# A graph network's adjacency matrix: one-hots with the edge blocks innermost, a matrix laid out by groups of five slots, and an earlier build

**Profile.** How to read it: one execution, slowest core, us unless ns; L and a number is a source line. 1 busy time by engine, 2 the same in 40 slices (tenths; PEclk the granted TensorE clock), 3 DMA queues, 4 the chain that set the end, 5 groups by cost and what they waited for, 6 DMA issues and landing times.

```text
span 1646.4 us, 31457 instructions
## 1 busy us (share of the span) xinstructions
PE 1183.1 (72%) x9933; PEld 954.7 (58%) x9933; DVE 1076.0 (65%) x2630; ACT 426.9 (26%) x1175; POOL 778.7 (47%) x780
## 2 busy tenths in 40 slices
PE   0057679957878777787656777676776707998998
PEld 0046669845656555565434555454554507998988
DVE  7699963557676776767626776767677666474332
ACT  0599963232121121212123111212112100001111
POOL 4300000017777777777556777777777751000000
PEclk9999999968998989889857999999999958998999
DMA  5700003003333333333222333333333341000000
GB/s 130 231 16 1 1 14 146 13 30 90 94 96 101 101 98 100 92 101 101 86 52 75 102 101 100 89 102 101 102 101 96 91 141 33 1 2 1 1 7 25
DMA packets 61818, 121.96 MB, mean 74 GB/s; under 512 B 18228, under 2 KB 34085, under 8 KB 61221
## 3 DMA queue, kind: packets, MB, share of 16 engines
q1 hardware_dynamic: 36558, 79.11, 14.6%
q0 software_dynamic: 25200, 42.02, 11.6%
HBM read 70.65 MB, written 57.22 MB: 78 GB/s over the span
## 4 chain that ended last, share of the span: by engine, by line
POOL 30%; issue 29%; PE 25%; DVE 6%; ACT 5%; DMA 3%; ACTq 1%; POOLq 0%; DVEq 0%; SPq 0%
POOL HL L447 28%; PE psall L614 16%; ACT weights L871 4%; PE psall L644 4%; POOL A L447 2%; PE psall L699 2%; PE psall L631 2%; DMA HL<-y_d,idx_ring 1%; PE psall L545 1%; DVE G L937 1%; PE psall L689 1%; ACT A L881 1%; DMA A<-dst_rows,row_i 1%; ACT XT L784 1%; DMA run_d<-G 0%
## 5 line engine op out<-in xcount | busy, mean ns | idle before, releaser
L447 POOL DMA_INDIRECT HL<-y_d,idx_ring x676 | 686.5, 1015 | 248.9 <-issue 201.7
L699 PEld LDWEIGHTS psall<-A 128*128 128x128 f16 x3900 | 351.4, 103 | 118.2 <-DVE A L1002 35.1
L699 PE MATMUL psall<-A 128*128 128x192 f16 x3900 | 380.0, 259 | 37.4 <-DVE HL L1054 37.4
L1002 DVE TENSOR_TENSOR A<-A 128x768 f16<-128x768 f16 (+2 forms) x630 | 366.0, 582 | 0.1
L614 PE MATMUL psall<-HL,A 128*128 128x192 f16 x3125 | 270.1, 251 | 54.9 <-DMA A<-lent_d 38.4
L614 PEld LDWEIGHTS psall<-HL,A 128*128 128x128 f16 x3125 | 268.5, 139 | 55.8 <-DMA A<-lent_d 38.7
L1040 DVE SCALAR_TENSOR_TENSOR G<-G,reset,psall 128x96 f32<-128x96 f32 x416 | 129.9, 312 | 164.2 <-PE psall L689 140.7
L689 PE MATMUL psall<-HL,ident 128*128 128x384 f32 x208 | 106.3, 597 | 150.4 <-DMA HL<-y_d,idx_ring 150.4
L685 PE MATMUL psall<-weights,HL 128*128 128x384 f32 x416 | 176.6, 507 | 17.1 <-ACT HL L833 17.1
L689 PEld LDWEIGHTS psall<-HL,ident 128*128 128x128 f32 x208 | 36.5, 208 | 206.0 <-DMA HL<-y_d,idx_ring 199.2
L968 DVE TENSOR_REDUCE G<-psall 128x96 f32<-128x192 f32 x125 | 43.6, 356 | 162.6 <-PE psall L614 161.6
(11 more groups left out here) (193 smaller groups left out, 1143.0 us busy)
## 6 DMA issues: line engine op xcount, KB each, us to landing
run_d<-G SPq DMA_DIRECT2D x104, 384.0 KB
HL<-ea_d SPq DMA_DIRECT2D x104, 128.0 KB
HL<-y_d,idx_ring POOLq DMA_INDIRECT x676
ea_d<-in_edge_attr SPq DMA_DIRECT2D x1, 6640.6 KB, 23.3
lent_d<-A SPq DMA_DIRECT2D x1, 4800.0 KB, 18.0
A<-lent_d SPq DMA_DIRECT2D x5, 960.0 KB, 4.8
y_d<-G SPq DMA_DIRECT2D x10, 240.0 KB, 2.0
X<-in_x SPq DMA_DIRECT2D x2, 1050.0 KB
```

The source lines that it names most:

```text
L447: return pool.indirect_dma_start(out=dest, out_offset=None, in_=table, in_offset=bass.IndirectOffsetOnAxis(ap=index, axis=0))
L699: mm = pe.matmul(PS[6][:, 0:2 * D], pick[:, q, j, :], parts[:, j, :, :].rearrange("p k d -> p (k d)"), start=(j == 0), stop=(j == J - 1))
L1002: return dve.tensor_tensor(pick[:, a, first:last, :], own_slot[:, a * P:(a + 1) * P].unsqueeze(1).to_broadcast([P, last - first, P]), slot ...
```

**Timings so far.**

- Time, median of 3 runs: 1651.95 us (1650.6 to 1653.11)
- Profiled execution, first to last instruction: 1646.4 us
- TensorE products, busy: 1183.1 us (72%)
- VectorE, busy: 1076.0 us (65%)
- GpSimd, busy: 778.7 us (47%)
- ScalarE, busy: 426.9 us (26%)
- Mean granted TensorE clock: 0.911

**Computes.**

```python
edge_index = jnp.stack([src, dst])
h = jnp.maximum(_layernorm(x, axis=-1), 0.0)
x = x + _L0_gnn_ref(h, L0_gnn_W, L0_gnn_b, src, dst)   # two hops, then a dense product
...
deg = segment_sum(ones_like(dst), dst, num_segments=n)
D_invsqrt = (jnp.clip(deg, 1.0, None) ** (-0.5))[:, None]
def unn_laplacian(x):                                  # a hop
    h = (x * D_invsqrt)[src]
    agg = segment_sum(h, dst, num_segments=n)
    return agg * D_invsqrt
```

**Change tried.** The one-hots of eight windows are laid out with the window innermost (`c w` in place of `w c`); VectorE compares a stored matrix `iota_mat`, each number repeated eight times, with the eight keys as they lie, and ScalarE's copies of the keys are gone. TensorE reads one window's one-hot with a step of eight elements. A is laid out by groups of five destination slots, so that ScalarE writes 1000 adjacent columns a half-step; a hop reads its block with a step of 125 elements in place of 625. The layernorm is cut in two (`centre`, `normalize`) with the squares on ScalarE; eight row gathers go ahead of the window keys' gathers, and twelve half-steps of the build ahead of resets, degrees, scaling and split. The first hop runs two groups behind the build. The scratch tiles over A start in its second half.

```diff
+GA = P * WC
+EARLY = 2
+LATE = 2
+DEGREES_AT = (3, 6, 9)
+SCALED_AT = 12
...
-        used = [0]
+        used = [2 * GA // 2]
...
-        spread = weights[:, 0:8 * P].bitcast(F16).rearrange("p (h w c) -> p h w c", h=2, w=8)
+        iota_mat = weights[:, 0:4 * P].bitcast(F16).rearrange("p (c w) -> p c w", w=8)
-        onehot = X32[:, 0:16 * P].bitcast(F16).rearrange("p (k h w c) -> p k h w c", k=2, h=2, w=8)
+        onehot = X32[:, 0:16 * P].bitcast(F16).rearrange("p (k h c w) -> p k h c w", k=2, h=2, w=8)
...
# GpSimd: order of the gathers
+            pool.wait_ge(s_row_i, 2)
+            for a in range(EARLY):
+                gather_rest(a)
             pool.wait_ge(s_win_i, 1)
             pool.wait_ge(s_keys_d, 32)
             for g in range(WG):
                 gather(window_keys[:, g, :, :].rearrange("p e k -> p (e k)"), keys_d,
-                       win_i[:, g:g + 1]).then_inc(s_win, 16)
+                       win_i[:, g:g + 1]).then_inc(s_win[g], 16)
+            for a in range(EARLY, WG):
+                gather_rest(a)
...
# TensorE
-            by_slot = A[:, :].rearrange("p (n b j) -> p n b j", b=J, j=J)
+            by_slot = A[:, :].rearrange("p (g n b j) -> p g n b j", g=NG, b=GR, j=J)
+            def block_of_A(b, j):
+                return by_slot[:, b // GR, :, b % GR, j]
...
-                                   onehot[:, 0, h, w, :], onehot[:, 1, h, w, 0:WC], start=True, stop=True)
+                                   onehot[:, 0, h, :, w], onehot[:, 1, h, 0:WC, w], start=True, stop=True)
...
-            for g in range(WG + 1):
-                todo = [(b, j) for b in range((g - 1) * GR, g * GR) for j in range(J)] if g else []
+            for g in range(WG + LATE):
+                todo = [(b, j) for b in range((g - LATE) * GR, (g - LATE + 1) * GR) for j in range(J)
+                        ] if g >= LATE else []
...
# ScalarE
+            def squares(g):
+                act.wait_ge(s_cen, g + 1)
+                act.activation(group(square0, g), group(H, g), ACT.Square).then_inc(s_sq, 1)
+            def evict(g, i, h):
+                act.wait_ge(s_amm, i * 2 + (g * HALVES + 2 + h + 1))
+                act.activation(
+                    A[:, bass.ds(i * (16 * WC) + (g * GA + h * 8 * WC), 8 * WC)].rearrange("p (a c) -> p a c", a=2),
+                    PSALL[:, 4 + 2 * h:6 + 2 * h, 0:4 * WC], ACT.Copy).then_inc(s_aev, 1)
+            for half in range(SCALED_AT):
+                evict(0, half // 2, half % 2)
+                if half in DEGREES_AT:
+                    count_signs(EARLY + DEGREES_AT.index(half))
             on_request(small[:, 3, 0:J], small[:, 2, 0:J], ACT.Sqrt)
             on_request(factor[:, 5, :], factor[:, 4, :], ACT.Sqrt)
             split(0, G)
-                        spread_keys(bass.ds(g * P + i * 16 + (16 + h * 8), 8), h)
...
# VectorE
+            def one_hots_of(half):
+                h = half % 2
+                dve.wait_ge(s_amm, half + 1)
+                for k, width in ((1, WC), (0, P)):
+                    hot = dve.tensor_tensor(
+                        onehot[:, k, h, 0:width, :], iota_mat[:, 0:width, :],
+                        key16[:, k, half * 8:half * 8 + 8].unsqueeze(1).to_broadcast([P, width, 8]), ALU.is_equal)
+                hot.then_inc(s_onehot, 1)
+            for g in range(2, NG):
+                normalize(g)
+            for g in range(WG):
+                window_key(g)
+            for half in range(SCALED_AT):
+                one_hots_of(half)
             v(dve.memset(reset[:, 0:1], 0.0))
...
-            for half in range(WG * HALVES):
-                h = half % 2
-                dve.wait_ge(s_amm, half + 1)
-                dve.tensor_tensor(
-                    onehot[:, 1, h, :, 0:WC], iota16[:, 0:WC].unsqueeze(1).to_broadcast([P, 8, WC]),
-                    key16[:, 1, half * 8:half * 8 + 8].unsqueeze(2).to_broadcast([P, 8, WC]), ALU.is_equal)
-                dve.wait_ge(s_spread, half + 1)
-                dve.tensor_tensor(onehot[:, 0, h, :, :], iota16.unsqueeze(1).to_broadcast([P, 8, P]),
-                                  spread[:, h, :, :], ALU.is_equal).then_inc(s_onehot, 1)
+            for half in range(SCALED_AT, WG * HALVES):
+                one_hots_of(half)
```

More of the change, by code:

```diff
@@ L114, in gnn_kernel @@
         window_keys = over_A(WG * 2 * P).rearrange("p (g e k) -> p g e k", g=WG, k=2)
+        sign_trash = over_A(T)
         row_trash = over_A(T)
-        sign_trash = over_A(T)
         half_off = over_A(J + 1)
@@ L140, in gnn_kernel @@
         X32 = X[:, :, :].rearrange("p j d -> p (j d)")
-        onehot = X32[:, 0:16 * P].bitcast(F16).rearrange("p (k h w c) -> p k h w c", k=2, h=2, w=8)
+        onehot = X32[:, 0:16 * P].bitcast(F16).rearrange("p (k h c w) -> p k h c w", k=2, h=2, w=8)
+        more_onehot = X32[:, 0:8 * P].bitcast(F16).rearrange("p (k w c) -> p k w c", k=2, w=8)
         more_keys = G32[:, 0:WG * 2 * P].rearrange("p (g e k) -> p g e k", g=WG, k=2)
@@ L211, in gnn_kernel @@
         s_win_i = sem("window_index_ready")
-        s_win = sem("window_keys_found")
+        s_win = [sem(f"window_keys_found{g}") for g in range(WG)]
         s_winT = sem("window_keys_transposed")
-        s_key16 = sem("window_keys_ready")
-        s_spread = sem("keys_spread")
+        s_cen = sem("rows_centred")
+        s_sq = sem("rows_squared")
+        s_deg = sem("degrees_used")
         s_onehot = sem("onehot_ready")
@@ L442, in _ @@
             pool.iota(iota16, [[1, P]], base=0, channel_multiplier=0,
+                      allow_small_or_imprecise_dtypes=True)
+            pool.iota(iota_mat, [[1, P], [0, 8]], base=0, channel_multiplier=0,
                       allow_small_or_imprecise_dtypes=True).then_inc(s_const, 1)
@@ L455, in _, with gather_rest @@
                 gather(found_rows[:, j, :], dst_rows, row_i[:, j:j + 1]).then_inc(s_found[0], 16)
+            def gather_rest(a):
+                for j in range(a * WN + 1, (a + 1) * WN):
+                    gather(found_rows[:, j, :], dst_rows, row_i[:, j:j + 1]).then_inc(s_found[1 + a], 16)
+            pool.wait_ge(s_row_i, 2)
+            for a in range(EARLY):
+                gather_rest(a)
             pool.wait_ge(s_win_i, 1)
@@ L460, in _ @@
                 gather(window_keys[:, g, :, :].rearrange("p e k -> p (e k)"), keys_d,
-                       win_i[:, g:g + 1]).then_inc(s_win, 16)
[L462 to L465, removed]
+                       win_i[:, g:g + 1]).then_inc(s_win[g], 16)
+            for a in range(EARLY, WG):
+                gather_rest(a)
             pool.wait_ge(s_amm, 2 + WG * P // 8)
-            pool.wait_ge(s_spread, WG * P // 8 + 2)
             pool.memset(weights[:, :], 0.0).then_inc(s_padw, 1)
@@ L523, in _, with turn_keys @@
             mm.then_inc(s_bcast, 1)
[L524 to L535, removed]
-            by_slot = A[:, :].rearrange("p (n b j) -> p n b j", b=J, j=J)
+            def turn_keys(found, g, k):
+                return pe.transpose(PS[g][:, k * P:(k + 1) * P], found[:, g, :, k], ident[:, :])
+            pe.wait_ge(s_win_i, 2)
+            pe.transpose(PS[3][0:1, 2 * P:3 * P], top[:, 0:1], ident[:, :])
+            for g in range(WG):
+                pe.wait_ge(s_win[g], 16)
+                for k in range(2):
+                    mm = turn_keys(window_keys, g, k)
+                mm.then_inc(s_winT, 1)
+            by_slot = A[:, :].rearrange("p (g n b j) -> p g n b j", g=NG, b=GR, j=J)
+            def block_of_A(b, j):
+                return by_slot[:, b // GR, :, b % GR, j]
             def first_hop(b, j):
@@ L544, in first_hop @@
                     pe.wait_ge(s_split, j // GR + 1)
-                mm = pe.matmul(PS[b % 4][:, 0:2 * D], by_slot[:, :, b, j], HL[:, j, :],
+                mm = pe.matmul(PS[b % 4][:, 0:2 * D], block_of_A(b, j), HL[:, j, :],
                                start=(j == 0), stop=(j == J - 1))
@@ L556, in build @@
                     mm = pe.matmul(PS[4 + 2 * h + w // 4][:, (w % 4) * WC:(w % 4 + 1) * WC],
-                                   onehot[:, 0, h, w, :], onehot[:, 1, h, w, 0:WC], start=True, stop=True)
+                                   onehot[:, 0, h, :, w], onehot[:, 1, h, 0:WC, w], start=True, stop=True)
                 mm.then_inc(s_amm, 1)
-            for g in range(WG + 1):
-                todo = [(b, j) for b in range((g - 1) * GR, g * GR) for j in range(J)] if g else []
+            for g in range(WG + LATE):
+                todo = [(b, j) for b in range((g - LATE) * GR, (g - LATE + 1) * GR) for j in range(J)
+                        ] if g >= LATE else []
                 for half in range(HALVES if g < WG else 0):
                     build(g * HALVES + half)
-                    if half == 2 and g:
-                        pe.wait_ge(s_aev, 2 + HALVES * g)
                     for b, j in todo[:STEPS] if half >= 2 else []:
@@ L581, in _ @@
                 pe.wait_ge(s_more_keys, r * (16 * WG) + 16 * WG)
```

(109 more changed lines are left out.)

**Estimate beforehand.** The first hop's last sum bounds the first 240 us, with TensorE the limit where hops join the build. The stage would end near 194 us instead of 240.7, 46 us less, 2 us left for hand-overs: 1608 us, range 1592 to 1632.

**After the run.** The kernel now needs 3.0% more time.

The changed kernel takes 1700.43 us (median of four runs, 1698.67 to 1702.15) where the kernel before takes 1651.36 us in the same rounds: 1.0296 times as long, 95% interval 1.0281 to 1.031. The forecast was 1608 us, range 1592 to 1632.

A forecast was written before the change was run, and what follows sets the result against it.

The forecast's parts named there:

- TensorE's share of a half-step: In the build, TensorE needs 0.61 us for eight products and 0.91 us for nine hop products, about 1.4 us together.
- the way to slower: VectorE slow for both one-hots, or TensorE at half rate on 16-byte steps: stage ends near 272 us, about 1684 us; slower 0.10.
- Eight keys innermost: VectorE's 1000-column one-hots, 1.197 us before, would cost like the 1024-column ones, 0.690 us: about 1.25 us a half-step.
- the build starts: First one-hot, at 75.8 us before behind the counting, would need only layernorm and keys: about 47 us.
- the stages behind it: Stages after the first hop's last sum: no gain expected, since their waits for the restored part of A are the same.
- the longer last piece: Hops left at the stage's end: lagging two groups instead of one doubles the last 10.5 us piece to 21 us.
- The sum itself: Adjacency stage: build resumes about 77 us, then 20 half-steps at 1.25, 48 at 1.45, 21 us of hops: ends near 194 us.
- half-steps with hops: 48 half-steps of the build where products and first-hop products both run, at 1.45 us each, TensorE the limit.
- the twelve early half-steps: Start of the build, ahead of resets, degrees, scaling and split: twelve half-steps from about 47 us until 62 us.
- the build goes on: After the twelve half-steps, resets, degrees, scaling and split (some 4 us and 10.2 us) stop the build until about 77 us.

**Why the prediction was wrong.**

**The main cause.** The new one-hot layout makes TensorE read the moving operand of the eight products (the one-hot of 125 columns that the PE rows read) with a step of 16 bytes, and that turns a gain of 52 us into a loss of 49 us. With the products reading adjacent elements of the same buffers, and nothing else changed (below: the dense run), the kernel took 1598.41 us; with the stationary operand alone read densely 1697.86 us; with the moving operand alone read densely 1598.81 us; the changed kernel takes 1700.43 us. The stage that the change touches, up to the last sum of the first hop, ends at 294.2 us in the changed kernel, at 240.7 us in the kernel before and at 190.5 us in the dense run. The step costs twice: the eight products themselves are slow, and the hops between them run at the lower level of the clock.

**The step that failed: the price of TensorE's share of a half-step (the eight windows made at a time), 0.61 us for eight products and 0.91 us for nine hop products, about 1.4 us together.** Both durations were taken over from a kernel whose one-hots were adjacent, although the change gives the products other addresses. Measured between weight loads, eight products take 1.75 us and nine hops 1.48 us, 3.23 us together; the dense run has 0.44 and 0.78 us. The prediction named the step of 16 bytes, but only as part of the way to slower, at a chance of 0.10. The rows before could not exclude it: the hops showed a large step for the stationary operand alone, which is indeed nearly free, and no row shown had a step on the moving side.

**The rival was sized wrongly too.** The prediction gave one price, a stage that ends near 272 us and 1684 us in all, to two mechanisms: VectorE slow for both one-hots, or TensorE reading at half its rate. The 272 us are VectorE's (47 + 80 x 2.35 + 15 + 21 = 271 us). Half the rate on TensorE, by the prediction's own terms, is 2 x 0.61 + 0.91 = 2.13 us for a half-step with hops, and the stage would end near 77 + 20 x 1.25 + 48 x 2.13 + 21 = 225 us: by this estimate still a gain on 240.7 us. It became a loss for two reasons. Eight stepped products take 1.75 us between weight loads, where eight dense ones take 0.89 us at the lower level (kernel before, 205.17 to 206.06 us) and 0.44 us at the upper, so the rate is a half against the lower level and a quarter against the upper. And the hops between them run at the lower level, 0.164 us in place of 0.083 us, a term that the prediction left out.

With all hops moved behind the build, and the step kept, the kernel took 1673.22 us. That gives back 27 us of the 102 us between the changed kernel and the dense one; estimated from the rows, 375 hops x 0.081 us = 30 us were at stake. The stage then still ends 77 us behind that of the dense run (267.1 against 190.5 us): about 44 us are the slower half-steps (the hops behind the build start at 213.1 us, in the dense run at 169.2 us), and about 33 us are hops that the dense run hides in its build (53.6 against 20.8 us of hops behind it).

**What held.** Eight keys innermost brings VectorE to its fast rate (679 ns in place of 1197 ns; forecast: as the 690 ns of the other), the build starts at 49.0 us (forecast about 47 us), the stages behind it are unchanged (1405.7 and 1406.1 us), and the longer last piece costs what was said: 20.8 us in the dense run (forecast 21 us), 24 us in the changed kernel, where the hops first run at the lower level.

**The sum itself was good for a kernel without the step.** The dense run ends the stage at 190.5 us (forecast 194 us). Two errors nearly cancel in it. The half-steps with hops take 1.28 us on average, not 1.45: TensorE's two shares take 0.44 + 0.78 = 1.22 us, and VectorE, busy for 20.00 of the 20 us from 140 us on, is the limit there, not TensorE. But the twelve early half-steps do not take 15 us: ScalarE counts four rows between evictions, about 3 us each time, and the ring, only two buffers deep, stands still. Timeline of the run with both operands dense, the first of ScalarE's four counts, the evictions and one-hots that wait behind them, and the end of the twelve:

```profile
55.35 0.63 ACT L869 ACTIVATE A<-A 128x416 f32<-128x416 f32 x1
...
58.27 1.88 ACT L888 ACTIVATE A<-psall 128x1000 f16<-128x1000 f32 x2
...
60.44 3.67 DVE L1200 TENSOR_TENSOR X<-weights,XT 128x1000 f16<-128x1000 f16 x6 [2.32 <-PE psall L573]
...
67.66 0.06 DVE L1213 MEMSET reset<- 128x1 f32 x1
```

The twelve half-steps last until 67.7 us there, and until 73.1 us in the changed kernel, where 62 us was forecast; the build goes on at 81.7 and 87.1 us, where 77 us was forecast.

**What to carry to other kernels.**

A layout that pleases the engine that writes a tile must be priced at the engine that reads it: where a change gives an instruction another step, its old duration is not a row that can be carried over. In this kernel, with 16-bit data and products of 125 columns, a step of two elements on both operands cost nothing clear of the spread, of four 18 us and of eight 102 us, and a step of eight on the stationary operand alone cost nothing: a step that has to be somewhere belongs on the stationary operand. And a chance of 0.10 for a mechanism that no row speaks for or against is too little.

**What the runs showed of the hardware that was not expected.**

The moving operand's pace went by the 16 bytes passed over, about 1.8 ns each (eight products with a step of 16 bytes in 1.81 us, sixteen with a step of 8 bytes in 1.81 us). With the step of 8 bytes it was the same at both levels of the clock (eight loads in 0.83 and 0.81 us); the step of 16 bytes was measured at the lower level alone. The stationary operand, with the same step of 16 bytes in the same products, lost about 0.01 us a product (0.52 against 0.44 us for eight).

A TensorE that is busy without a pause can stay at its lower level. In the changed kernel it was busy, by the profile, throughout from 90 to 271 us, first with stepped products alone, from 130 us on with hops between them, and rose to the upper level only at 275.1 us, some 4 us into the hops alone. With the moving operand alone stepped it rose at 269.8 us, with all hops behind the build at 217.0 us, 4 us into the hops. With both operands dense it rose at 112.2 us and with a step of 8 bytes at 114.6 us, soon after the hops had joined the products. Busy times and granted clock of the changed kernel in the build and behind it (columns: PE, PEld, DVE, ACT and POOL busy, granted clock, DMA share, GB/s):

```profile
160.00:172.00 12.00, 12.00 (x65) 9.52 (x64) 5.13 (x10) 3.58 (x4) 0.00 (x0) 1.00 0.00 0
275.00:290.00 15.00, 15.00 (x184) 15.00 (x183) 2.81 (x8) 0.00 (x0) 0.00 (x0) 1.00 0.03 5
```

```profile
203.20:206.50 3.30, 3.30 (x28) 3.29 (x28) 3.21 (x5) 2.88 (x3) 0.00 (x0) 0.50 0.02 5
```

```profile
203.78 1.39 PEld L545 LDWEIGHTS psall<-HL,A 128*128 128x128 f16 x9
...
205.17 0.94 PEld L556 LDWEIGHTS psall<-X 128*128 128x128 f16 x8
...
206.06 1.00 PEld L545 LDWEIGHTS psall<-HL,A 128*128 128x128 f16 x9
```

So early in a trace the level has to be read from the pace of a known product. The Trainium skill (TensorE: Matmul & The Clock Gate, Part 1) names the two levels, 1.2 and 2.4 GHz; the two paces agree with them.
